# Cross-attention's loop with six batches an iteration in place of two

## The diff under test

The loop of `run_turns`, which four engines share, has five iterations of six batches. The tasks of a batch, their order and their semaphores are as before. SyncE's loop is not touched.

```diff
+        LOOP = 6
+        assert (B - 2) % LOOP == 0 and LOOP % 2 == 0
+
         def run_turns(eng, do_task, do_round, skip=lambda task, turn: None):
...
             turn(0, 0, first=True)
-            with eng.Fori(0, B // 2 - 1) as pair:
-                turn(2 * pair + 1, 1)
-                turn(2 * pair + 2, 0)
+            with eng.Fori(0, (B - 2) // LOOP) as n:
+                for k in range(LOOP):
+                    turn(LOOP * n + k + 1, (k + 1) % 2)
             turn(B - 1, 1, last=True)
```

## The program it belongs to

```
q = _w8a8_linear(x, wq, bq).reshape(B, N, H, D).transpose(0, 2, 1, 3)
k = (cond @ wk.T + bk).reshape(B, L, H, D).transpose(0, 2, 1, 3)
v = (cond @ wv.T + bv).reshape(B, L, H, D).transpose(0, 2, 1, 3)
scores = jnp.einsum('bhnd,bhld->bhnl', q, k) * inv_sqrt_d + mask[:, None]
attn = jax.nn.softmax(scores, axis=-1)
o = jnp.einsum('bhnl,bhld->bhnd', attn, v)
o = o.transpose(0, 2, 1, 3).reshape(B, N, C)
return _w8a8_linear(o, wo, bo)
```

## The kernel as it stood

| | before |
|---|---|
| median of 3 runs | 4297.15 us (4296.39 to 4300.14) |
| span of the profiled execution | 4293.6 us |
| TensorE busy in the span | 3851.9 us (90%) |
| DVE, ACT, Pool busy | 2586.9, 1705.4, 646.0 us |
| cross-attention's units, first to last exponential | 1047.4 to 3526.4 us |
| DMA of instructions | 297 + 118 packets, 4.87 + 0.97 MB |

### Profiler output for the unedited kernel

How to read it: one execution, slowest core, us unless ns; L and a number is a source line. 1 busy time by engine, 2 the same in 40 slices (tenths; PEclk the granted TensorE clock), 3 DMA queues, 4 the chain that set the end, 5 groups by cost and what they waited for, 6 DMA issues and landing times. The chain is left out here.

```text
span 4293.6 us, 98259 instructions
## 1 busy us (share of the span) xinstructions
PE 3851.9 (90%) x34364; PEld 2651.9 (62%) x34364; DVE 2586.9 (60%) x6225; ACT 1705.4 (40%) x3482; POOL 646.0 (15%) x784
## 2 busy tenths in 40 slices
PE   7999999966989889889889988988988987999998
PEld 6999999963555555555555555555555545666665
DVE  4444444454667666666666666666756745666665
ACT  3223222222444444444444544544544433333232
POOL 0000000021111011011111110110101102243222
PEclk9999999987999899999999999989999968999999
DMA  2000000014635436446445354454453411000000
GB/s 91 13 12 11 11 11 11 8 38 77 105 74 103 86 71 110 84 80 103 77 88 100 71 103 88 83 95 86 88 97 74 86 28 54 16 11 11 19 11 12
DMA packets 121851, 257.48 MB, mean 60 GB/s; under 512 B 18564, under 2 KB 99276, under 8 KB 118364
## 3 DMA queue, kind: packets, MB, share of 16 engines
q1 hardware_dynamic: 113136, 243.95, 30.2%
q10 hardware_dynamic: 8300, 7.69, 0.6%
HBM read 99.79 MB, written 9.83 MB: 26 GB/s over the span
## 5 line engine op out<-in xcount | busy, mean ns | idle before, releaser
L1388 DVE CUSTOM_DVE_ANT_0 ca_rowmax<-ca_rowmax,ca_msk 100x1024 f32<-100x1024 f32 (+1 forms) x1024 | 926.9, 924 | 460.9 <-PE ca_rowmax L1163 452.7
L1098 ACT ACTIVATE ca_prob<-ca_unit 128x400 f32<-128x400 f32 (+1 forms) x1536 | 759.0, 501 | 824.6 <-PE ca_unit L1283 802.4
L1163 PE MATMUL ca_rowmax<-ca_ks,ca_qs 96*100 96x512 bf16 (+1 forms) x1536 | 518.5, 407 | 155.9 <-DMA ca_ks<-ca_ks 78.3
L1283 PEld LDWEIGHTS ca_unit<-ca_qs,ca_ks 99*128 99x128 bf16 (+1 forms) x6144 | 413.5, 102 | 280.9 <-issue 177.7
L1246 PE MATMUL ca_acc<-ca_prob,ca_vaug 128*17 128x100 f32 x12288 | 576.9, 262 | 0.0
L1283 PE MATMUL ca_unit<-ca_qs,ca_ks 99*128 99x100 bf16 (+1 forms) x6144 | 569.3, 216 | 1.3 <-issue 0.3
L1002 POOL TENSOR_TENSOR ca_key_part<-ca_key_rest,ca_key_part 128x512 bf16<-128x512 f32 (+1 forms) x192 | 209.7, 1099 | 2028.8 <-ACT ca_key_part L1063 2028.8
L1136 PE MATMUL ca_ring<-ca_wvT,ca_ctxT 128*128 128x256 f32 (+1 forms) x1536 | 441.8, 419 | 0.4 <-DVE ca_vaug L1362 0.4
L1129 PE MATMUL ca_ring<-ca_ctxT,ca_wkT 128*128 128x512 f32 (+1 forms) x768 | 365.7, 600 | 3.9 <-DVE ca_key_rest L1347 2.2
L1163 PEld LDWEIGHTS ca_rowmax<-ca_ks,ca_qs 96*100 96x100 bf16 x1536 | 157.6, 128 | 323.3 <-issue 213.3
L1136 PEld LDWEIGHTS ca_ring<-ca_wvT,ca_ctxT 128*128 128x128 f32 (+1 forms) x1536 | 297.8, 202 | 84.1 <-issue 27.6
(11 more groups left out here) (258 smaller groups left out, 6549.7 us busy)
## 6 DMA issues: line engine op xcount, KB each, us to landing
ca_ks<-ca_key_part SPq DMA_DIRECT2D x768, 90.2 KB, 4.2
ca_ks<-ca_ks SPq DMA_DIRECT2D x64, 722.0 KB, 5.8
ca_ctx<-in_ctx SPq DMA_DIRECT2D x32, 1408.0 KB
ca_ks<-ca_ks SPq DMA_DIRECT2D x64, 361.0 KB, 8.8
ca_msk<-in_mask_BxSxS_ff SPq DMA_DIRECT2D x32, 564.1 KB
sa_w_stage<-in_L_attn_w_qkv SPq DMA_DIRECT2D x12, 512.0 KB, 5.2
sa_x_in<-in_x ACTq DMA_DIRECT2D x8, 400.0 KB
sa_x_res<-in_x SPq DMA_DIRECT2D x8, 400.0 KB
```

Source lines behind the costliest of these rows:

```text
L1098: act.activation(prob[0:rows(t), u % 3, :], unit[bank][0:rows(t), 0:QUAD * N], ACT.Exp)\
L1163: last = pe.matmul(rowmax[0:N, s0:s1], qs[0:STACK, par, h, :], ks[0:STACK, par, h, s0:s1], start=True, stop=True)
L1283: return pe.matmul(unit[bank][0:rows(t), j * N:(j + 1) * N], ks[:, par, h, s], qs[:, par, h, :], start=(j == 0), stop=True, skip_group_che ...
L1388: dve.tensor_tensor_reduce(rowmax[0:N, s0:s1], rowmax[0:N, s0:s1], msk[:, par, s0:s1], 1.0, -3.0e38, ALU.add, ALU.max, top[:, bank, h:h + ...
```

## Measured

The edit saved 1.7% of the run time.

With six batches an iteration the kernel took 4228.15 us (median of 4 runs, 4227.72 to 4229.04). The kernel before took 4298.65 us on the same chip (4 runs). The ratio is 0.9832 with a 95% interval of 0.9818 to 0.9846: faster by 70.5 us, or 1.7%.

A forecast was written before the change was run, and what follows sets the result against it. TensorE was taken to set the pace in cross-attention's batches. Ten returns fewer at 6.2 to 6.65 us give 62 to 66 us, less perhaps a few us; 64 us off 4297 us makes 4233 us, range 4215 to 4255 us.

The forecast's parts named there:

- the gaps belong to the returns: TensorE's transposes after a loop return: 28 idle gaps with nothing to wait for, 86.9 us, two for each of 14 returns.
- The price of a return: Return from loop end to head in cross-attention: 6.2 to 6.65 us each, 62 to 66 us for the ten removed.
- The give-back: TensorE's waits for the stacked keys, 78.3 us in 26 places, may grow and return a few us of the gain.
- the other engines' returns lie under TensorE's gap: ACT, DVE and Pool return at the same place and are through when TensorE restarts; no time of their own counted.
- The way to a slower kernel: Longer body stops streaming ahead: 6.65 us gap at all 31 seams, 17 more, 113 us, 4410 us; slower given 0.04.

## Review

### Why the prediction was right, and the terms that it left out or took too small

The main cause of the gain is that TensorE and DVE return to the head of the loop ten times fewer, and that each such return costs the kernel 7 us: 6.2 us in which TensorE stands idle and 3.0 us by which its matmuls behind that are slower, less 2.1 us that a later wait takes back. The kernel went from 4298.65 to 4228.15 us, 7.05 us a return; with all returns gone it took 4199.58 us, 7.1 us for each of the last four (6.5 to 7.9 us by the single runs). With TensorE's returns alone put back it took 4296.42 us, which is the time before.

- **That the gaps belong to the returns** was right. The prediction counted 28 gaps without a cause on TensorE, two for each of 14 returns. After the change there were 8, two for each of 4, and with TensorE alone back at two batches there were 28 again. The Trainium skill says why a return should stall, in "Runtime: NRT & Kernel Launch", section "Instruction fetch mechanics": code is fetched in order in blocks of 16 KiB, and a taken branch whose target lies outside the blocks held has to wait for its block. By that rule, the traces agree: the DMA queue of instructions that follows TensorE's loop moved 297 packets (4.87 MB, 16.4 KB each) in the two kernels where TensorE has two batches an iteration, and 273 in the four where it has six, 2.4 packets fewer for each return. With thirty it moved 255, 4.5 fewer for each of the last four returns, so a return has no fixed number of packets. The second queue of instructions moved 118 packets before and 140 after, and doesn't follow the returns. That the engine waits for these packets was not measured, and what it does in the gaps stays open.
- **The price of a return** was taken as 62 to 66 us for ten, by the gap alone (6.2 us on average) and by two pairs of batches, one with a return and one without (6.65 us). It measured 68.5 us between the loop's ends in the trace and 70.5 us by the medians. This is the mis-sized term: the prediction took the gap for nearly the whole price. Two more terms stand beside it, of unlike sign. One return of the kernel after shows the first: the granted clock was 0.57 around the gap and 0.55 in the 5.60 us of work behind it, and 1.00 after that. With ten returns fewer TensorE's matmuls took 30.0 us less, and the prediction had nothing for this, though its own rows showed 72.34 us busy at a clock of 0.89 in a batch with a return and 69.98 us at 0.95 in the one ahead of it. The section "What you observe" of "TensorE: Matmul & The Clock Gate" in the Trainium skill tells that the first of a long row of matmuls are slow and the later ones almost twice as fast. The trace agrees: the first four key products after a gap take 3.08 us, those at a seam (the border between two batches) without one 1.88 us. Against this stand 21.2 us of give-back.
- **The give-back** was called a few us. The wait for the stacked keys grew from 78.3 to 99.5 us, 2.1 us a return. Before the change a batch with a return waited 1.8 us for them on average and one without 3.1 us. The first pair of batches that was read in the trace before had all three terms: 6.59 us of gaps, matmuls longer by 72.34 - 69.98 = 2.36 us, and a wait for the stacked keys of 2.22 us in the short batch alone. Their sum is 6.73 us, and the batches differ by 6.67 us. The prediction found that difference as large as the gap and took it for the gap. The means over the whole trace before would have been closer: 82.17 us for the 14 batches with a return, 74.84 us for the 17 without, 7.3 us apart. The forecast gain of 64 us is only 6.5 us short of the measured one because the two terms, 30.0 us missed and 21.2 us taken as a few, cancel for the greater part. That much is luck.
- **That the other engines' returns lie under TensorE's gap** was right of the kernel before and after, where all return together: with the other three rid of their ten returns and TensorE's kept, the kernel took 4296.42 us, which can't be told from the time before. It was wrong as a statement that they cost nothing. With TensorE's loop alone made longer the kernel took 4271.67 us. DVE came back 2.8 to 3.2 us late and held up the rounded output that TensorE's next task needs, so TensorE waited up to 3.6 us for it and was busy for 43.8 us more over the 31 batches than after the change, with the same matmuls; with DVE's made longer too, 4228.11 us; with ACT's in place of DVE's, 4274.3 us. The change gains what it does because it lengthens both loops.
- **The way to a slower kernel**, a longer body that no longer streams ahead and has a gap at every seam, did not come about even with thirty batches in the body: no seam there has such a gap, and a batch takes 75.04 us on average.

### What to carry to other kernels

Look at the head of each loop body on the engine that sets the pace: idle time there that nothing explains can be the larger part of the price of a return, and here a longer body bought the price back in proportion to the returns left out. Count the slow clock behind the gap as well as the gap, and subtract what existing waits will take back; the difference of the means over all batches with and without a return gives the three together. A return of a second engine can hide under the first one's, so lengthen the loops of those that hand over to each other at the seam, and leave the others' be.

### What the hardware showed beyond that

- TensorE's return has two gaps, with one transpose between them: 3.1 to 4.1 us, then 2.2 to 3.0 us. DVE's return, seen where TensorE has none, has one of 2.8 to 3.2 us.
- The gaps of one return, 3.76 and 2.72 us with a single transpose between them, went with a granted clock of 0.57, and the 5.60 us of unbroken work behind them with 0.55. The stretch after that had 1.00. TensorE's busy time falls by 3.0 us for each return taken away, nearly half of the gap's 6.2 us.
- ACT's return doesn't show: where it returned and TensorE didn't, its first two waits for TensorE were 0.69 and 1.54 us, as at a seam without a return. With ACT's and Pool's loops at two batches and the other two at six the kernel took 4228.11 us. SyncE's loop had two batches an iteration in all the kernels, so what its returns cost was not measured.
- The length of the body, two, six or thirty batches, changed nothing else that these runs can show: batches without a return average 74.84 us with two, 75.07 us with six and 75.04 us with thirty. The wait for the stacked keys in them is 3.1 us with two and 3.5 us with six, more than the difference.
